# Merging the two small power operations of a step on POOL into one of 128x8

## What was changed

The vector of both variances becomes one tile `ve` of 128x2x4, and so do the two results (`rs`, two buffers). One power a step makes the first norm's scales of batch s+1 and the second norm's of batch s-2; at both ends of the walk it makes only the half that exists. For that, the first norm's statistics of a batch are taken on DVE one step earlier, behind the last low part of the step instead of behind the first. The second norm's scales no longer go straight from POOL into the rows of `x1`: ACT copies them there, and the scatter waits for that copy. The expert choice and the shift read the scales from `rs`.

```diff
+        ve = sb("ve", [P, 2, NT])
+        ve1, ve2 = ve[:, 0, :], ve[:, 1, :]
+        rs = [sb(f"rs{i}", [P, 2, NT]) for i in range(2)]
+        rs1 = [rs[i][:, 0, :] for i in range(2)]
+        rs2 = [rs[(i + 1) % 2][:, 1, :] for i in range(2)]
...
+            def scale_in_rows(b):
+                act.wait_ge(s_rs, b + 4)
+                act.activation(per_token(x1[b % X1S][:], SCALE), rs2[b % 2], ACT.Copy).then_inc(s_row, 1)
...
                     if t == 1:
                         number_tokens(s)
+                        if s >= 2:
+                            scale_in_rows(s - 2)
...
+            scale_in_rows(B - 2)
             for k in range(QUARTERS):
                 split_quarter(1, 1, k, None)
             normalise(0)
             copy_transposed(0)
+            scale_in_rows(B - 1)
             normalise(1)
...
             def choose(b):
...
-                dve.wait_ge(s_rs2, b + 1)
+                dve.wait_ge(s_rs, b + 4)
...
-                dve.tensor_tensor(logit[:], row[:, :, 0:E], row[:, :, SCALE:SCALE + 1].to_broadcast([P, NT, E]),
+                dve.tensor_tensor(logit[:], row[:, :, 0:E], rs2[b % 2].unsqueeze(2).to_broadcast([P, NT, E]),
...
             statistics1(1)
             low_x(1)
+            statistics1(2)
...
             for s in range(1, B):
                 low_mj(s, 0)
-                if s < B - 1:
-                    statistics1(s + 1)
-                else:
+                if s == B - 1:
                     for k in range(HALF_H):
                         split_quarter(0, 0, k)
...
                 add_x1(s - 1, 2)
                 low_mj(s, 3)
+                if s < B - 2:
+                    statistics1(s + 2)
                 add_x1(s - 1, 3)
                 statistics2(s - 1, 1)
                 variance2(s - 1)
...
-            def scale1(b):
-                pool.wait_ge(s_ve1, b + 1)
+            def powers(s):
+
+                which = slice(0 if s + 1 < B else 1, 2 if s >= 2 else 1)
+                if s + 1 < B:
+                    pool.wait_ge(s_ve1, s + 2)
+                    if s >= 1:
+                        pool.wait_ge(s_mjl, NT * s)
+                        pool.wait_ge(s_ds1, s)
+                if s >= 2:
+                    pool.wait_ge(s_ve2, s - 1)
+                if s >= 4:
+                    pool.wait_ge(s_sh2, s - 3)
+                    pool.wait_ge(s_row, s - 3)
+                pool.tensor_tensor(rs[(s + 1) % 2][:, which, :], ve[:, which, :], minus_half[:, which, :], ALU.pow).then_inc(s_rs, 1)
+
+            def scale_by_degree(b):
+                pool.wait_ge(s_rs, b + 1)
                 if b >= 2:
-                    pool.wait_ge(s_mjl, NT * (b - 1))
                     pool.wait_ge(s_mi, NT * (b - 1))
-                pool.tensor_tensor(rs1[b % 2][:], ve1[:], minus_half[:], ALU.pow).then_inc(s_rs1, 1)
-                if b == 0:
-                    flag_large()
-                    pool.wait_ge(s_deg, 1)
-                pool.wait_ge(s_rs1, b + 1)
-                pool.tensor_tensor(ds1[b % 2][:], rs1[b % 2][:], deg[:], ALU.mult).then_inc(s_ds1, 1)
-
-            def scale2(b):
-                pool.wait_ge(s_ve2, b + 1)
-                pool.tensor_tensor(per_token(x1[b % X1S][:], SCALE), ve2[:], minus_half[:], ALU.pow).then_inc(s_rs2, 1)
+                pool.tensor_tensor(ds1[b % 2][:], rs1[b % 2], deg[:], ALU.mult).then_inc(s_ds1, 1)
...
             def scatter_rows(b, tiles=range(NT)):
                 pool.wait_ge(s_slot, 2 * (b + 1))
                 pool.wait_ge(s_no, b + 1)
                 pool.wait_ge(s_sh2, b + 1)
+                pool.wait_ge(s_row, b + 1)
...
-            scale1(0)
+            powers(-1)
+            flag_large()
+            pool.wait_ge(s_deg, 1)
+            scale_by_degree(0)
             for s in range(B):
                 if s >= 1:
                     add_mi(s - 1, 1)
-                if s >= 2:
-                    scale2(s - 2)
+                if s < B:
+                    powers(s)
                 if s >= 3:
                     scatter_rows(s - 3)
                 add_mi(s, 0)
                 if s + 1 < B:
-                    scale1(s + 1)
+                    scale_by_degree(s + 1)
...
             add_mi(B - 1, 1)
-            scale2(B - 2)
+            powers(B)
             scatter_rows(B - 3, range(HALF, NT))
             scatter_rows(B - 2, range(1))
-            scale2(B - 1)
+            powers(B + 1)
```

More of the change, by code:

```diff
@@ L88, in moe_gnn_kernel @@
         ones_w = sb("ones_w", [P, P])
-        minus_half = sb("minus_half", [P, NT])
+        minus_half = sb("minus_half", [P, 2, NT])
         token_no = sb("token_no", [P, T // P], I32)
@@ L150, in moe_gnn_kernel @@
         st1 = sb("st1", [P, 2, 6])
-        ve1 = sb("ve1", [P, NT])
-        rs1 = [sb(f"rs1_{i}", [P, NT]) for i in range(2)]
+        ve = sb("ve", [P, 2, NT])
[3 more added lines that the diff above has]
+        rs2 = [rs[(i + 1) % 2][:, 1, :] for i in range(2)]
         ds1 = [sb(f"ds1_{i}", [P, NT]) for i in range(2)]
         st2 = [sb(f"st2_{i}", [P, 2, 6]) for i in range(2)]
-        ve2 = sb("ve2", [P, NT])
         logit = sb("logit", [P, NT, E])
@@ L226, in moe_gnn_kernel @@
         s_bn1, s_ve1 = sem("bn1"), sem("var_and_eps1")
-        s_rs1, s_ds1 = sem("inverse_std1"), sem("degree_times_inverse_std1")
+        s_rs, s_ds1 = sem("inverse_stds"), sem("degree_times_inverse_std1")
         s_pj, s_pi = sem("products_j"), sem("products_i")
@@ L235, in moe_gnn_kernel @@
         s_bn2, s_ve2 = sem("bn2"), sem("var_and_eps2")
-        s_rs2, s_sh2 = sem("inverse_std2"), sem("shift2")
+        s_row, s_sh2 = sem("inverse_std2_in_rows"), sem("shift2")
         s_gate = sem("gate_steps")
@@ L666, in evict_j @@
                 if t == 0:
-                    act.wait_ge(s_rs1, b + 1)
+                    act.wait_ge(s_rs, b + 1)
                     if b >= 2:
@@ L810, in statistics1 @@
                 if b >= 1:
-                    dve.wait_ge(s_rs1, b)
-                dve.tensor_scalar(ve1[:].rearrange("p (h u) -> p h u", h=2), st1[:, :, 2::3], 1.0 / D, EPS,
+                    dve.wait_ge(s_rs, b)
+                dve.tensor_scalar(ve1.rearrange("p (h u) -> p h u", h=2), st1[:, :, 2::3], 1.0 / D, EPS,
                                   ALU.mult, ALU.add).then_inc(s_ve1, 1)
@@ L837, in variance2 @@
                 if b >= 1:
-                    dve.wait_ge(s_rs2, b)
-                dve.tensor_scalar(ve2[:].rearrange("p (h u) -> p h u", h=2), st2[b % 2][:, :, 2::3], 1.0 / D, EPS,
+                    dve.wait_ge(s_rs, b + 3)
+                dve.tensor_scalar(ve2.rearrange("p (h u) -> p h u", h=2), st2[b % 2][:, :, 2::3], 1.0 / D, EPS,
                                   ALU.mult, ALU.add).then_inc(s_ve2, 1)
@@ L882, in shift2 @@
                 halves = x1[b % X1S][:].rearrange("p (h u) n -> p h u n", h=2)
-                dve.wait_ge(s_rs2, b + 1)
-                dve.scalar_tensor_tensor(halves[:, :, :, SHIFT], st2[b % 2][:, :, 1::3], -1.0, halves[:, :, :, SCALE],
+                dve.wait_ge(s_rs, b + 4)
+                dve.scalar_tensor_tensor(halves[:, :, :, SHIFT], st2[b % 2][:, :, 1::3], -1.0, rs2[b % 2].rearrange("p (h u) -> p h u", h=2),
                                          ALU.mult, ALU.mult).then_inc(s_sh2, 1)
```

## What the kernel has to compute

```python
# graph layer on the first norm of x
z = (x - mean(x)) / sqrt(var(x) + 1e-5)
deg = adj.sum(axis=1)
x = x + deg[None, :, None] * (z @ Wi.T + b) + einsum('ij,bjo->bio', adj, z @ Wj.T)
# mixture of 8 experts on the second norm of the new x, one expert for each token
z = (x - mean(x)) / sqrt(var(x) + 1e-5)
idx = argmax(z @ Wg + bg, axis=-1)
x = x + (relu(z @ W1[idx] + b1[idx]) @ W2[idx] + b2[idx])
```

## Baseline

| what | value |
|---|---|
| median of 3 runs | 448.87 us (448.6 to 449.56) |
| profiled execution: own time / span of its profile | 447.39 / 445.7 us |
| granted PE clock, mean of the span | 0.988 of full speed |
| PE busy | 417.7 us (94%) |
| DVE busy | 321.8 us (72%) |
| POOL busy | 312.3 us (70%) |
| ACT busy | 251.1 us (56%) |

### Its profile

One profiled execution on the slowest core, in us unless ns is written; L12 is line 12 of the kernel. 1 busy time (PEld: TensorE's weight loads), 2 busy tenths in 40 slices (PEclk: granted clock), 3 DMA queues, 4 the chain that ended last, 5 costly groups with the idle time before them and its releaser, 6 DMA issues.

```text
span 445.7 us, 12119 instructions
## 1 busy us (share of the span) xinstructions
PE 417.7 (94%) x3386; PEld 402.1 (90%) x3387; DVE 321.8 (72%) x839; ACT 251.1 (56%) x607; POOL 312.3 (70%) x351
## 2 busy tenths in 40 slices
PE   8899999999999999869699899999999999999990
PEld 5699999999999999858699899999899988999990
DVE  4859888888888888877557667577577776676550
ACT  5854444444455554534467577567566756665660
POOL 5265888888888888855356776677668667677762
PEclk9999999999999999999899999999999999999996
DMA  7972444444444431245535463242242413221110
GB/s 248 343 250 97 143 143 143 143 143 144 146 149 157 153 112 49 98 136 177 145 95 194 131 205 107 82 174 95 83 169 95 163 59 119 69 65 65 46 47 1
DMA packets 40479, 57.78 MB, mean 130 GB/s; under 512 B 4734, under 2 KB 29182, under 8 KB 40448
## 3 DMA queue, kind: packets, MB, share of 16 engines
q1 hardware_dynamic: 29536, 35.22, 25.1%
q0 software_dynamic: 6624, 16.92, 10.0%
q10 hardware_dynamic: 4288, 5.25, 3.5%
HBM read 38.07 MB, written 20.62 MB: 132 GB/s over the span
## 4 chain that ended last, share of the span: by engine, by line
PE 36%; POOL 22%; issue 14%; DMA 13%; DVE 5%; POOLq 5%; SPq 2%; ACT 1%; DVEq 0%; ACTq 0%
PE ao_ps L519 12%; PE pi_ps L498 10%; PE pj_ps L498 10%; POOL res L1259 8%; DMA rt<-expert_rows 7%; POOL out L1165 6%; DMA out<-y,tok 3%; POOL hl_ L1254 3%; POOL tok_early L1264 3%; DVE y L988 2%; PE ao_ps L515 2%; DMA expert_rows<-filling 2%; POOLq L1251 1%; DMA xt<-x_t 1%; POOLq L1259 1%
## 5 line engine op out<-in xcount | busy, mean ns | idle before, releaser
L1165 POOL DMA_INDIRECT out<-y,tok x72 | 75.1, 1043 | 68.0 <-DVE y L988 55.8
L1208 POOL DMA_INDIRECT expert_rows<-x,slot_i x64 | 69.4, 1084 | 21.3 <-issue 16.9
L756 ACT ACTIVATE hr<-pj_ps,b_t 128x256 f32<-128x256 f32 x72 | 34.2, 476 | 72.2 <-PE pj_ps L590 70.4
L670 ACT ACTIVATE mj_h<-pj_ps,rs 128x264 fp32r<-128x264 f32 x64 | 30.7, 482 | 65.5 <-PE pj_ps L498 64.0
L966 DVE TENSOR_TENSOR hl_<-hr,hh 128x256 fp32r<-128x256 f32 x108 | 46.0, 427 | 28.7 <-ACT hh L759 25.7
L519 PE MATMUL ao_ps<-mj_h,adj_h 128*128 128x264 f32 x256 | 64.8, 284 | 0.0
L519 PE MATMUL ao_ps<-mj_l,adj_h 128*128 128x264 f32 x256 | 64.7, 284 | 0.0
L1200 POOL TENSOR_TENSOR x<-xin,mi 128x528 f32<-128x528 f32 x32 | 44.8, 1399 | 12.0 <-ACT xin L681 11.9
L604 PE MATMUL ao_ps<-ew_h,hh 128*128 128x256 f32 x152 | 45.2, 298 | 3.4 <-DVE hl_ L966 1.8
L519 PEld LDWEIGHTS ao_ps<-mj_l,adj_h 128*128 128x128 f32 x256 | 48.2, 188 | 0.0
L519 PEld LDWEIGHTS ao_ps<-mj_h,adj_h 128*128 128x128 f32 x256 | 48.2, 188 | 0.0
(11 more groups left out here) (194 smaller groups left out, 1384.4 us busy)
## 6 DMA issues: line engine op xcount, KB each, us to landing
rt<-expert_rows SPq DMA_DIRECT2D x38, 260.0 KB
xt<-x_t SPq DMA_DIRECT2D x16, 512.0 KB, 4.5
xin<-x SPq DMA_DIRECT2D x16, 512.0 KB, 3.6
stage<-L_ffn_W ACTq DMA_DIRECT2D x10, 512.0 KB, 4.1
stage<-L_ffn_W SPq DMA_DIRECT2D x6, 512.0 KB, 9.9
expert_rows<-filling SPq DMA_DIRECT2D x9, 260.0 KB, 2.8
out<-y,tok POOLq DMA_INDIRECT x72
stage<-adj_t SPq DMA_DIRECT2D x2, 512.0 KB, 7.5
```

The lines of the kernel that those rows point to most:

```text
L670: act.activation(mj_h[b % 2][:, t, :], pj_ps[t % 2][:, 0:GX], ACT.Identity, scale=rs1[b % 2][:, t:t + 1]).then_inc(s_mjh, 1)
L756: act.activation(hr[:, c, :], h_ps[c], ACT.Relu, bias=b1_t[:, bass.ds(e * KH + c, 1)]).then_inc(s_hr, 1)
L1165: pool.indirect_dma_start(out=out_rows, out_offset=bass.IndirectOffsetOnAxis(ap=tokens.bitcast(U32), axis=0), in_=values, in_offset=None, ...
L1208: pool.indirect_dma_start(out=rows, out_offset=bass.IndirectOffsetOnAxis(ap=slot_i[b % 2][:, t:t + 1].bitcast(U32), axis=0), in_=x1[b % X1 ...
```

## A guess before measuring

The prediction took PE to set the pace in the steps, busy for all 78.00 of 78 us. Every term, from POOL's saved power to the seam, was 0 us, so the sum was 0 us and the forecast 448.9 us, range 447.7 to 450.5.

## On the chip

Change in run time: +3.2%.

The changed kernel takes 463.05 us (median of 4 runs, 461.12 to 463.44); the kernel before takes 448.81 us beside it. The ratio is 1.0321, with a 95% interval of 1.0294 to 1.0349: 14.2 us slower. The profiled execution took 461.12 us and has a span of 459.4 us.

What follows compares the result with a forecast made beforehand.

Steps and rivals of the forecast that it cites:

- PE sets the pace, and POOL isn't behind: In the steps: PE busy for all 78.00 of 78 us; POOL, busy 66.97, is released by the second norm's variance.
- Joining the powers frees up to 1.08 us of POOL, worth nothing: POOL in each step: at most 1.08 us saved, turned into a longer wait for the same release; 0 us.
- DVE idles 0.84 us where the statistics go, gets the 1.5 us back earlier in the next step, and PE doesn't notice: 0 us: DVE behind the last low part: about 1.5 us moved there, regained next step; PE, two PSUM banks ahead, unaffected; 0 us.
- named this wait in half a sentence: DVE in each step: second variance some 0.6 us later and the expert choice waits for the power; no separate size.
- The last steps and the seam, where the first stage hands over to the second, cost nothing: Stage end: scatters start as before; ACT's copy, splits and first tile end at 192.1, before PE's transposes at 192.28; 0 us.
- The strongest way to the other side: Delayed variance, doubled power and ACT's seam hold-up make PE about a microsecond late: 450.2 us; slower by over 0.2%: chance 0.23.

## Looking back

### Why the prediction was wrong

The forecast was 448.9 us, no change; measured were 463.05 us, 3.2% slower.

**The main cause.** The change makes DVE's step longer than PE's, by two terms that add up. First, DVE now idles 1.29 us a step for the power of the second norm: the statistics of the first norm, 1.4 us of DVE work, used to run in the time that POOL needs for this power, and the change moved them away while it made the power longer. Second, at their new place the small variance operation behind them meets POOL's addition of x and mi and stands still beside it, 1.12 us instead of 0.17. DVE had 1.06 us to spare in a step of 10.77 us; the two terms make 2.24 us, and the step 11.84 us. From the first full power to the last, twelve steps, that makes 13.5 us, of the 13.7 by which the spans of the two traces differ. PE shows it as twelve waits for the expert choice, 11.0 us, where the kernel before has none.

**How far it is shown.** With the variance moved behind the other statistics, away from the addition, the changed kernel took 449.17 us. With its input in PSUM and every instruction in place it took 0.16 us beside the same addition, and the kernel 452.04 us. With other DVE work put into the wait, and the standstill left, the kernel took 453.71 us. So either term alone nearly fits into DVE's slack, and both together don't. The statistics moved alone, with both powers apart as before, cost 2.5 us only (450.79 against 448.24 us): DVE then waited 1.22 us a step for the two powers, but its variance met no addition. No run took both terms away at once, so the 0.9 to 5.5 us by which the runs with one term lie above the kernel before are in part unassigned (the 0.9 us lies within the noise). ACT, which waited for the same power, is no cause: its copy put to the end of the step left 462.7 us.

**Step by step.**

- "PE sets the pace, and POOL isn't behind" was right for the kernel before: PE was busy for 78.00 of 78 us, and POOL's work was 66.97. It was taken to hold for the changed kernel too, where PE is busy for 72.28.
- "Joining the powers frees up to 1.08 us of POOL, worth nothing" was right in that POOL's time was worth nothing, and too narrow. A power of eight columns takes 1.67 us, against two of about 1.04, so it frees 0.4 us. But the power is also a delay on DVE's path, which the forecast didn't price: it counted POOL's load and not the time from DVE's variance to DVE's choice. Cutting the power in two brought the wait from 1.29 to 0.42 us, but the kernel to 466.21 us, as the variance then stood still through both of POOL's additions, 2.42 us.
- "DVE idles 0.84 us where the statistics go, gets the 1.5 us back earlier in the next step, and PE doesn't notice: 0 us" is the step that failed. The work can't be got back, since its old place was cover for the power; without it the expert choice just waits. The forecast named this wait in half a sentence and gave it no price. In place of 0 us, DVE lost 1.29 us a step to the wait and 0.95 to the standstill. With the statistics moved alone PE hardly noticed, at 10.81 us a step: there the variance waited 0.82 us for the first norm's own power, past POOL's first addition, and joining the powers took that wait away.
- The standstill wasn't in the sum at all, though the trace of before holds one: at the end of the steps the variance of the second norm takes 1.52 us instead of 0.17, beside an addition of POOL. The long operation was there to be read, and the new place of the variance could have been laid beside POOL's rows. DVE, and then POOL, in the kernel before:

```profile
185.94 1.52 DVE L839 TENSOR_SCALAR ve<-st 128x4 f32<-128x4 f32 x1
```

```profile
186.10 1.33 POOL L1200 TENSOR_TENSOR x<-xin,mi 128x528 f32<-128x528 f32 x1
```

- "The last steps and the seam, where the first stage hands over to the second, cost nothing" held: ACT's copy and the work behind it ended 1.2 us ahead of PE's transposes, and from the last power to the end of the span it is 251.0 us before and 250.9 after. PE waits longer for the choice behind the steps (2.8 us against 1.0), but PE's waiting isn't what sets the time there.
- The strongest way to the other side put the delayed variance and the longer power together, as about a microsecond once. Both recur in each step, and the size was 13.5 us in twelve steps.

The Trainium skill, "SBUF — State Buffer", section "Who interferes with whom", says that VectorE and GpSimd share a pair of SBUF ports, that a VectorE `tensor_scalar` in a two-port mode contends for it, and that the loser "fully blocks". The trace agrees: 1.12 us instead of 0.17 beside POOL's addition. The Trainium skill, "VectorE: DVE Perf Modes", section "Mode 2×_2P — use both read ports for one tensor", ties this mode to operands in SBUF; the 0.16 us with the input in PSUM agrees.

### What to carry to other kernels

An operation that stands between a request to another engine and the use of its answer is cover, even if it has nothing to do with either: before moving it, write down the time from request to answer and what will fill it. Add up what each engine loses in one period against its slack, as two losses that fit or nearly fit alone (here 0.95 and 1.29 us against 1.06) may not fit together, and a small miss is paid in every step. Before moving a small SBUF operation on VectorE, lay its new place beside GpSimd's tensor operations, and look in the trace for instances of the same line that take several times their median.

### What the runs showed of the hardware

- With the power cut in two, the variance on DVE waited not for one POOL instruction but for the end of a row of them: 2.42 us through an addition, a 128x4 product and a second addition, which followed each other with no gap in the profile (128.86 to 131.63 us). DVE asked at 129.25 us and wasn't let in between. The Trainium skill, "SBUF — State Buffer", section "Who interferes with whom", has the pair held for the whole instruction; by that alone the wait would have ended with the first addition at 130.21 us, and the measurement differs. Issued with POOL already in the small product (at 132.54 us against 132.51, the statistics moved alone), the same operation took 0.20 us.
- POOL can be the one that takes longer. A scatter of POOL takes 0.97 us, and 1.65 us where it starts beside DVE's `xt_lo`, a subtraction with both inputs in SBUF. With `xt_lo` moved into the wait for the power, the four scatters of a step took 0.97 to 1.04 us each. What holds the scatter isn't shown. In the changed kernel, POOL and then DVE:

```profile
134.88 0.97 POOL L1225 DMA_INDIRECT expert_rows<-x,slot_i  x1 [0.30 <-ACT mi L681]
136.15 1.65 POOL L1225 DMA_INDIRECT expert_rows<-x,slot_i  x1 [0.30 <-issue]
```

```profile
135.75 1.22 DVE L827 TENSOR_TENSOR xt_lo<-xt,xt_hi 128x1024 fp32r<-128x1024 f32 x1
```

- Not every pair collides. DVE's additions that read PSUM kept their 0.42 us beside POOL's additions (0.41 us at 131.96 us, inside an addition from 131.85 to 133.19, with the variance moved behind the other statistics), and the same `xt_lo` beside POOL's wide power left both at their usual 1.22 and 1.67 us (137.44 us, with the work in the wait).
- POOL's power costs 1.02 to 1.08 us for four columns and 1.67 for eight; as an estimate from these two sizes, about 0.4 us and 0.16 us a column.
